# Sixteen attention groups written out without a loop, outputs turned in the score banks, and the softmax division moved to the next stage

### What does this kernel compute?

```python
x = x + 0.5 * lora_ffn(norm(x)); x = x + sparse(norm(x))
x = x + 0.5 * lora_ffn(norm(x)); x = x + 0.5 * bin_ffn(norm(x))
x = x + attn(norm(x));           x = x + 0.5 * bin_ffn(norm(x))
...
scores = einsum('bqhd,bkhd->bhqk', rope(q), rope(k)) / sqrt(16)
probs  = softmax(where(causal, scores, min), axis=-1)
out    = einsum('bhqk,bkhd->bqhd', probs, v) ; return out @ wo
```

### Which lines change?

The 16 groups are all written out. Ring, banks and semaphore counts are worked out when the program is built, and one timing model (`weave`) orders TensorE's work through all groups. The turned outputs take slots of the three score banks, and ScalarE takes them out, sums and outputs apart, undivided. The last product with the values of a group comes after the fourth score of the next one. In the last stage VectorE inverts all sums at once, and GpSimd multiplies a tile by them where ScalarE had copied it.

```diff
-        def turns(eng, turn, steps=None, per=0):
-            turn(0, 0, 0)
-            rounds = (GROUPS - 4) // NBUF
-            with eng.Fori(0, rounds) as i:
...
-            turns(pe, turn)
+            for G in range(GROUPS):
+                turn(G, G % NBUF, G // NBUF)
...
+        VALUE_LATE = 3
+        COPY_O = {1: 5, 0: 36}
+        TURN_O = {1: 9, 0: 40}
+        def main_plan(G):
+            main = []
+            for n, (j, h, half) in enumerate(KEYED):
+                if n == TURN_O[1] and not is_first(G):
+                    main.append(("o", G - 1, 1))
+                if n == TURN_O[0]:
+                    main.append(("o", G, 0))
+                main.append(("score", n))
+                if n == VALUE_LATE and not is_first(G):
+                    main.append(("value", G - 1, QT - 1, 1))
...
+        def bank_free(eng, what):
+            if SLOT[what] >= NBANK:
+                before = BANKED[SLOT[what] - NBANK]
+                if before[1] == "o":
+                    eng.wait_ge(o_taken, O_COUNT[before] + 1)
+                else:
+                    eng.wait_ge(exped, before[0] * NK + before[2] + 1)
...
+            def take_o(G, G1, half):
...
+                act.wait_ge(o_turned, G1 * 2 + half + 1)
+                nc.scalar.copy(g.sums[:, t:t + QT // 2, h:h + GH], o[:, :, :, HD])
+                dst = g.vo[:, t:t + QT // 2, h * HD:(h + GH) * HD]
+                nc.scalar.copy(dst.rearrange("p t (h d) -> p t h d", h=GH), o[:, :, :, 0:HD]).then_inc(o_taken, 1)
...
-            def outputs(base, n, bank, half, G1):
...
-                own.then_wait(dve, nc.vector.reciprocal(inv, o[:, :, :, HD]))
...
-                nc.vector.tensor_tensor(dst.rearrange("p t (h d) -> p t h d", h=GH), o[:, :, :, 0:HD],
-                                        inv.unsqueeze(3).broadcast_to((P, QT // 2, GH, HD)), ALU.mult).then_inc(ring_done, 1)
...
# last stage
-                    nc.scalar.copy(xn[p][:], g.vo[:, t, :]).then_inc(xn_ready, 1)
...
+            def divide(s, t, T, p):
+                at_least(pool, xt_ready, T - 1)
+                nc.gpsimd.tensor_tensor(xn[p][:].rearrange("p (h d) -> p h d", d=HD), g.vo[:, t, :].rearrange("p (h d) -> p h d", d=HD),
+                                        g.sums[:, t, :].unsqueeze(2).broadcast_to((P, HEADS, HD)), ALU.mult).then_inc(xn_ready, 1)
...
+            if not normed[0]:
+                nc.vector.reciprocal(g.sums[:], g.sums[:]).then_inc(inverted, 1)
```

More of the change, by code:

```diff
@@ L2 @@
+import itertools
 from contextlib import ExitStack
@@ L426, in normalise @@
                 if not normed[s]:
-                    nc.scalar.copy(xn[p][:], g.vo[:, t, :]).then_inc(xn_ready, 1)
                     return
+                if s and isinstance(t, int) and t == 0 and not normed[s - 1]:
+                    act.wait_ge(xn_ready, T)
                 act.wait_ge(rstd_ready, T + normed_before(s) + 1)
@@ L483, in inverse_deviation @@
                 nc.gpsimd.tensor_tensor(shift[p][:], neg_mean[p][:], rstd[p][:], ALU.mult).then_inc(rstd_ready, 1)
+            def divide(s, t, T, p):
+                at_least(pool, xt_ready, T - 1)
+                nc.gpsimd.tensor_tensor(xn[p][:].rearrange("p (h d) -> p h d", d=HD), g.vo[:, t, :].rearrange("p (h d) -> p h d", d=HD),
+                                        g.sums[:, t, :].unsqueeze(2).broadcast_to((P, HEADS, HD)), ALU.mult).then_inc(xn_ready, 1)
             def tile(s, t, T, p):
+                near = neighbour(kinds, s, t, 3)
+                if near is not None and not normed[near[0]]:
+                    divide(near[0], near[1], T + 3, 1 - p)
                 on = neighbour(kinds, s, t, LEAD)
@@ L503, in _ @@
                 inverse_deviation(0, T, T % 2)
+            if not normed[0]:
+                pool.wait_ge(inverted, 1)
+                for T in range(3):
+                    divide(0, T, T, T % 2)
             over_tiles(pool, kinds, tile_and_side, own, {k: 6 * (k != OUT_PROJ) for k in kinds})
@@ L917, in attention @@
         neg_turned = sb("neg_turned", [3 * GH * QT, P], BF16)
-        inv_sum = sb("inv_sum", [P, 2, QT // 2 * GH])
         ident_b = sb("ident_b", [P, P], BF16)
@@ L929, in attention @@
         scored, exped, valued, v_ready = (sem(n) for n in ("scored", "exped", "valued", "v_ready"))
-        o_copied, ring_ready, ring_done, neg_ready = (sem(n) for n in ("o_copied", "ring_ready", "ring_done", "neg_ready"))
-        own_vector, pool_ready, diagonals = sem("own_vector"), sem("pool_ready"), sem("diagonals")
+        o_copied, o_turned, o_taken = (sem(n) for n in ("o_copied", "o_turned", "o_taken"))
+        ring_ready, ring_done, neg_ready = (sem(n) for n in ("ring_ready", "ring_done", "neg_ready"))
+        own_vector, pool_ready = sem("own_vector"), sem("pool_ready")
         block = ctx.enter_context(nc.Block())
@@ L954, in keys, with is_first, is_last @@
             return min((i + 1) * P - half * D, D)
[L956 to L962, removed]
+        def is_first(G):
+            return G == 0
+        def is_last(G):
+            return G == GROUPS - 1
         def ring_plan(G):
-            last = GROUPS - 1
-            outputs = [("o", 0), ("o", 1)] if not is_first(G) else []
             plan = []
@@ L970, in ring_plan @@
                 plan += [("max", u, 1) for u in UNITS[0 if is_first(G) else HU:]]
-                after_next = UNITS[:HU] if not isinstance(G, int) or G + 2 <= last else []
+                after_next = UNITS[:HU] if G + 2 < GROUPS else []
                 plan += [("max", u, 2) for u in after_next[:TURN_LATE]] + [("turn",)]
                 plan += [("max", u, 2) for u in after_next[TURN_LATE:]]
-            return plan[:MAX_FIRST] + outputs + plan[MAX_FIRST:]
+            return plan
+        RING_BASE = list(itertools.accumulate((len(ring_plan(G)) for G in range(GROUPS)), initial=NU + 1))
@@ L976, in turned @@
         def turned(G):
[L978 to L996, removed]
+            return RING_BASE[G] + ring_plan(G).index(("turn",)) + 1
@@ L1009, in woven @@
[L1009 to L1017, removed]
-                    else:
[L1019 to L1044, removed]
@@ new lines, in main_plan @@
+                        main.append(("value", G, j - 1, 1))
+            if is_last(G):
+                main += [("value", G, QT - 1, 1), ("o", G, 1)]
+            return main
+        BANKED = [(G,) + what for G in range(GROUPS) for what in main_plan(G) if what[0] != "value"]
+        SLOT = {what: n for n, what in enumerate(BANKED)}
+        O_COUNT = {what: n for n, what in enumerate(w for w in BANKED if w[1] == "o")}
+        def bank_free(eng, what):
[5 more added lines that the diff above has]
+                    eng.wait_ge(exped, before[0] * NK + before[2] + 1)
@@ new lines, in attention, with weave @@
+        HOP, PE_COL, ACT_COL, ACT_FIXED, DVE_COL, DVE_FIXED, O_COPY, O_TAKE = 160, 1 / 2.4, 0.81, 115, 1.042, 85, 560, 650
+        def weave():
+            out = []
+            clock = scalar = vector = 0.0
+            free, exp_done, ring_free = {}, {}, [0.0] * NBANK
+            group_done, value_done, copied, n_ring = {}, {}, {}, NU + 1
+            neg_at = 0.0
+            for G in range(GROUPS):
+                main, plan, order = main_plan(G), ring_plan(G), []
+                while main or plan:
+                    main_at = ring_at = float("inf")
+                    if main:
+                        what = main[0]
+                        if what[0] == "value":
+                            main_at = group_done[what[1], what[2]] + HOP
+                        else:
+                            s = SLOT[(G,) + what]
+                            main_at = free[s - NBANK] + HOP if s >= NBANK else 0.0
+                            if what[0] == "o":
+                                main_at = max(main_at, copied[what[1:]] + HOP)
+                    if plan:
+                        unit = plan[0]
+                        ring_at = ring_free[n_ring % NBANK] + HOP
+                        if unit[0] == "turn":
+                            ring_at = max(ring_at, neg_at + HOP)
+                    if ring_at <= max(clock, main_at):
+                        plan.pop(0)
+                        order.append(("ring", n_ring, unit))
+                        if unit[0] == "max":
+                            w = keys(unit[1][1], unit[1][2])
+                            clock = max(clock, ring_at) + w * PE_COL + 8
+                            vector = max(vector, clock + HOP) + w * DVE_COL + DVE_FIXED
+                            if unit[1] == UNITS[-1]:
+                                neg_at = vector + 900
+                            if unit[2] == 2 and unit[1] in UNITS[:TURN_LATE]:
+                                vector += 250
+                        else:
+                            clock = max(clock, ring_at) + P * PE_COL
+                            vector = max(vector, clock + HOP) + 300
+                        ring_free[n_ring % NBANK] = vector
```

(177 more changed lines are left out.)

30 lines of the change are left out of this document (7 added, 23 removed).

### What did one profiled run look like?

The page is one execution under the profiler, slowest core; times in us unless marked ns, Lnnn a source line. Parts: engine busy times, 40 slices in busy tenths (PEclk is TensorE's granted clock), DMA queues, the critical chain, the costliest instruction groups (busy, mean ns, idle before and its releaser), DMA issues. The chain is left out here.

```text
span 1170.5 us, 23699 instructions
## 1 busy us (share of the span) xinstructions
PE 1054.7 (90%) x6366; PEld 653.7 (56%) x6366; DVE 779.3 (67%) x2303; ACT 569.2 (49%) x1186; POOL 281.5 (24%) x514
## 2 busy tenths in 40 slices
PE   1799999999899999079999899989989999998998
PEld 1688788888678788013344344434433444436887
DVE  2677666775556666187888788868867888803464
ACT  1444445443223333006466566656656666784332
POOL 1244777442235665620000000000000000000031
PEclk7799999999889999558799999999998999999999
DMA  8500000000003233544323224333331443000012
GB/s 260 178 1 0 1 0 1 0 1 1 36 16 94 81 97 91 107 90 56 56 43 48 44 39 56 56 58 56 46 50 22 56 56 56 3 1 1 0 55 90
DMA packets 46056, 58.67 MB, mean 50 GB/s; under 512 B 12136, under 2 KB 24808, under 8 KB 45936
## 3 DMA queue, kind: packets, MB, share of 16 engines
q1 hardware_dynamic: 39360, 55.27, 22.9%
q10 hardware_dynamic: 6576, 1.99, 1.1%
HBM read 40.07 MB, written 16.78 MB: 49 GB/s over the span
## 5 line engine op out<-in xcount | busy, mean ns | idle before, releaser
L1216 ACT ACTIVATE att_probs<-att_scores 128x512 f32<-128x512 f32 (+3 forms) x768 | 328.3, 494 | 191.3 <-PE att_scores L1148 169.8
L1272 DVE CUSTOM_DVE_ANT_0 att_ring<-att_ring,att_behind 128x128 f32<-128x128 f32 (+3 forms) x512 | 248.8, 501 | 70.9 <-PE att_ring L1120 62.6
L1120 PE MATMUL att_ring<-att_k_rows,att_q_rows 96*128 96x512 bf16 (+3 forms) x768 | 235.1, 350 | 40.1 <-DMA att_k_rows<-k_parts 31.0
L1144 PE MATMUL att_scores<-att_q_rows,att_k_rows 99*128 99x512 bf16 (+3 forms) x768 | 230.6, 338 | 22.2 <-issue 12.1
L1120 PEld LDWEIGHTS att_ring<-att_k_rows,att_q_rows 96*128 96x128 bf16 x768 | 67.0, 99 | 205.9 <-DVE att_part_max L1272 95.6
L1276 DVE TENSOR_REDUCE att_part_max<-att_ring 128x1 f32<-128x512 f32 x256 | 176.0, 687 | 8.6 <-PE att_ring L1120 8.1
L1159 PE MATMUL att_o<-att_probs,att_v_rows 128*32 128x512 f32 (+3 forms) x1536 | 160.8, 497 | 0.0
L1241 POOL COPY att_v_rows<-v_then_o 128x512 f32 (+1 forms) x16 | 9.8, 613 | 485.5 <-PE att_o L1159 485.4
L1144 PEld LDWEIGHTS att_scores<-att_q_rows,att_k_rows 99*128 99x128 bf16 x768 | 74.6, 99 | 85.6 <-ACT att_probs L1216 40.7
L1148 PE MATMUL att_scores<-att_ident_b,att_causal 128*128 128x128 bf16 x512 | 109.6, 222 | 0.0
L375 PE MATMUL ffn_y_bank<-w_hi,ffn_xt_lo 128*128 128x512 f32 x192 | 82.7, 430 | 1.6 <-DVE x L562 1.6
(11 more groups left out here) (170 smaller groups left out, 1860.9 us busy)
## 6 DMA issues: line engine op xcount, KB each, us to landing
att_q_rows<-q_parts SPq DMA_DIRECT2D x96, 128.0 KB, 4.4
att_k_rows<-k_parts SPq DMA_DIRECT2D x90, 128.0 KB, 6.8
q_parts<-qkv_parts SPq DMA_DIRECT2D x48, 128.0 KB, 2.3
k_parts<-qkv_parts SPq DMA_DIRECT2D x48, 128.0 KB, 2.3
x<-in_L_attn_data SPq DMA_DIRECT2D x4, 1024.0 KB, 12.3
out<-x SPq DMA_DIRECT2D x16, 256.0 KB, 2.0
v_then_o<-in_L_ffn_W_base SPq DMA_DIRECT2D x1, 1024.0 KB, 6.7
mask_in<-in_L_attn_mask SPq DMA_DIRECT2D x1, 1024.0 KB, 9.3
```

Source lines behind the costliest of these rows:

```text
L1120: nc.tensor.matmul(bank[:, 0:w], q_rows[buf][0:ROWS, h, i * P:(i + 1) * P], k_rows[buf][0:ROWS, h, half * D:half * D + w], start=True, sto ...
L1144: last = nc.tensor.matmul(bank[:, 0:z - a], k_rows[buf][0:ROWS + 3, h, j * P:(j + 1) * P], q_rows[buf][0:ROWS + 3, h, a:z], start=True, st ...
L1216: nc.scalar.activation(probs[j % 2][:, h, a:z], scores[n % NBANK][:, 0:z - a], ACT.Exp, scale=float(HD) ** -0.5).then_inc(exped, 1)
L1272: nc.vector.tensor_tensor_reduce(out=bank[:, 0:w], in0=bank[:, 0:w], in1=behind[:, D - w:D], scale=1.0, scalar=NEG, op0=ALU.add, op1=ALU.m ...
```

### How fast was the old version?

| what | us |
|---|---|
| median of three runs | 1173.97 |
| profiled execution / its span | 1172.38 / 1170.5 |
| TensorE busy / VectorE / ScalarE / GpSimd | 1054.7 / 779.3 / 569.2 / 281.5 |
| of 950 to 1000, TensorE / VectorE / ScalarE busy | 49.39 / 43.39 / 33.52 |
| TensorE at a score of a loop round, released by "issue", 3 times | 12.1 (longest 4.3) |
| group 15's last output leaves VectorE; last stage's first copy starts | 1059.62 + 0.42; 1060.34 |

### What happened to the run time?

Change in run time: +0.55%.

The changed kernel took 1179.58 us (median of seven runs, 1178.43 to 1183.47) against 1173.18 us for the kernel before, run beside it: a ratio of 1.0055, 95% interval 1.0033 to 1.0078. I had forecast 1142 us and a range of 1122 to 1158.

What follows compares the result with a forecast made beforehand. TensorE was taken as the engine nearly always busy, with VectorE behind it and not the first limit. Gains of 27 and 9 us less 4 us made 32 us, from 1173.97 to about 1142 us, range 1122 to 1158.

Steps and rivals of the forecast that it cites:

- The loop: Group loop: writing it out brings ten groups from 337.3 us to 310.2 us, giving back about 27 us.
- Outputs off VectorE and last values put off: Each group: 1.4 us of VectorE work moves to ScalarE; with last values put off, 0.6 us gained, 9 us over 15.
- The last stage: Start of last stage: inverting 512 sums takes 2 to 5 us, GpSimd's tile about 1.28 us; 4 us lost.
- The way to a slower kernel: Score banks: outputs held for ScalarE stall exponentials, 2 us a group; with no loop gain about 1205 us; slower 0.04.

### Why was the prediction wrong?

**The main cause.** TensorE's new order of work puts the units of the ring (the second scores, whose row maxima VectorE takes) too early in each group. That cost 2.2 us in every group and used up what the removed loop gave back. Changing one constant in the model that makes this order, so that the ring units reach to the end of the group, brought the changed kernel from 1179.6 to 1149.1 us with nothing else touched; a group went from 33.24 to 31.03 us.

**The step that failed.** The forecast was a sum of three terms: 27 us back for the loop, 9 us back for taking the outputs off VectorE and putting the last values off, 4 us paid in the last stage. It had no term for the order of TensorE's work. I treated that order as given, though the change replaced the model that makes it, and a group's length was a matter of that order. Measured, the order was worth 30.5 us: 1179.6 us with the one that the change made, 1149.1 us with the ring spread.

**How the order costs time.** Two ways were seen. VectorE has almost no work in the last 5 us of a group (0.09 us busy of 5), while some of TensorE's remaining scores wait 0.17 to 0.62 us for ScalarE to empty a bank. Ring units could have used this time: in one group of the changed kernel the last 12 scores, with the values and turnings among them, took 6.62 us with 3 ring units, and with the ring spread they took 7.59 us with 12. So nine units cost 1.0 us there, while the rest of the group became 2.8 us shorter without them, 0.8 of it the wait for rows that comes next. And TensorE reaches the first unit on freshly loaded rows before they have landed, 12.3 us of waiting over twelve groups. With half of the row copies left out the second way is gone and the kernel takes 1168.6 us, 11 us less; the other 19 us or so went only with the order. These 19 us are 1.5 us a group; 0.6 of these are TensorE's wait for the maxima that it turns (7.2 us over twelve groups with half of the rows left out), which also came too early. The rest is not divided further. The old kernel, written out and given an early ring by its own model, lost 9.4 us (1143.6 to 1153.0) with a dry stretch of up to 3.3 us.

**The loop: right.** I counted that a kernel whose groups all run at the pace of those outside the loop would save 27 us. With the loop written out alone the kernel took 1143.6 us against 1171.3, 27.7 us less. The three crossings make 21.6 us of it; the rest came from ordinary groups, which took 30.8 us where they had taken 31.5, for a reason that is not shown. The round change itself, two stretches of the kernel before and the same two of the written-out one (busy us and count of TensorE, weight loads, VectorE, ScalarE, GpSimd; granted clock, DMA share, GB/s):

```profile
669.00:674.00 5.00, 0.95 (x12) 0.48 (x5) 0.00 (x0) 0.58 (x1) 0.61 (x1) 0.68 0.64 145
674.00:679.00 5.00, 5.00 (x24) 3.05 (x22) 3.18 (x13) 2.90 (x6) 0.00 (x0) 0.63 0.92 145
```

```profile
669.00:674.00 5.00, 5.00 (x32) 2.77 (x32) 4.34 (x16) 4.65 (x10) 0.61 (x1) 1.00 1.02 152
674.00:679.00 5.00, 4.97 (x34) 1.72 (x33) 4.58 (x16) 3.58 (x8) 0.00 (x0) 1.00 1.09 134
```

Inside the first stretch of the kernel before, one part of it and two lines of the timeline (start us, us, instruction, idle before):

```profile
671.00:673.00 2.00, 0.00 (x0) 0.00 (x0) 0.00 (x0) 0.58 (x1) 0.00 (x0) 0.50 0.64 145
671.74 0.58 ACT L1205 COPY att_o_t<-att_o 128x512 f32<-128x512 f32 x1 [3.01 <-issue]
673.25 0.61 PE L1144 MATMUL att_scores<-att_q_rows,att_k_rows 99*128 99x512 bf16 x1 [4.05 <-issue]
```

At the change of round TensorE stands idle for 4.05 us and ScalarE for 3.01 us, both released by "issue" (they waited for nothing that the profile shows), and VectorE does nothing from 669 to 674 us. TensorE's granted clock falls in the gap: it was 0.96 from 669 to 671, and from 671 to 673, when TensorE did nothing, it was 0.50, the lower of its two levels (1.2 GHz). The lower level lasts into the work that follows, so that the mean is 0.63 from 674 to 679, and it is paid on top of the gap. The Trainium skill's page "Runtime: NRT & Kernel Launch", section "Instruction fetch mechanics", says that a taken branch to code outside the loaded window has to fetch it before execution goes on. The stop of TensorE and ScalarE, which no other engine releases, agrees, though no run here shows the fetch by itself.

**Outputs off VectorE and last values put off: 9 us expected, none found.** I put 0.6 us a group on these. With the ring spread, a group of the changed kernel takes 31.03 us; the old one with only its loop written out takes 30.85 us on average over the same twelve groups. VectorE gave up 1.4 us a group, but it was not the limit: it was busy for 4.2 to 4.6 us of 5 through most of a group of the written-out kernel. The two kernels still order TensorE's work differently, and neither part was run by itself, so this shows that the two together gained nothing in the better of the two new orders, and not what each is worth.

**The last stage: 4 us expected, 5.0 measured.** Inverting 512 sums took 3.35 us, inside the 2 to 5 estimated from 16 in 253 ns. GpSimd's product took 1.06 to 1.07 us, less than the 1.28 taken from its bias sums, and TensorE's matmuls waited for it once, at the first tile. From the stage's first work to its first matmul it is 4.6 us where it had been 0.7, 3.9 more and close to the 4 us expected. The remaining 1.1 us falls where TensorE, idle for longer, ran at a lower granted clock: 0.50 from 1066 to 1074 us, against 0.65 from 1064 to 1068 and 1.00 after that in the kernel before. The stage went from 110.2 to 115.2 us.

**The way to a slower kernel was named, in the wrong place.** I put 2 us a group on outputs that hold score banks until ScalarE has copied them, and took it to happen only if the loop gave nothing. With the outputs turned in their own banks and the order kept, the kernel took 1178.6 us and a group 33.1 us: the banks were not it. The 2 us were there all the same, from the order; that the two sizes agree is luck.

**What the busy share could not say.** TensorE was busy for 90% of the span before and after the change, 91% with the ring spread, and 4.67 of 5 us even in the dry stretch. The Trainium skill's page "Trainium Kernel Development and Optimization", section "Performance Expectations", calls matmul busy time a bad metric for how close a kernel is to roofline (the limit that the chip sets), because matmuls are pipelined. The traces agree, since shares of 90% and 91% went with groups of 33.2 and 31.0 us. VectorE's share per 5 us, the engine that was not the limit, showed the fault.

### What carries over to other kernels?

When a change replaces the schedule of an in-order engine, price the schedule itself: look for the stretch in which one of its two streams has run out, and for units moved ahead of their data. Here a side stream (the ring) that was placed as early as its model allowed left the main stream's waits bare at the end of each group, and pacing it to last as long as the main one gave 30.5 us back. And try the loop alone first: here it was the whole gain (27.7 us), and no run showed a gain from the rest of the change.

### What was not expected of the hardware?

A crossing into a new round of a long loop cost 5.6 to 9.4 us (37.14, 38.14 and 40.97 us against 31.5), of which TensorE's first gap at issue was 3.8 to 4.3. At the second and third crossing TensorE stopped at issue once more, for 1.64 and 1.57 us, some 3.5 us after it had started again and in the middle of turning the outputs, so that the stops at issue come to 4.0, 5.5 and 5.8 us. The rest falls in the stretch of lower granted clock and refilled banks that followed (0.63 from 674 to 679 us, 0.74 from 774 to 779, 0.50 from 875 to 885); no run parts these two. Taking the turned outputs out of PSUM is no dearer on ScalarE, which only copies them, than on VectorE, which also divided: 16 sums per partition in 0.17 us and 256 outputs in 0.38 us, where VectorE's reciprocal and product took 0.25 and 0.43 us.
